# A second, wider rounding step and split constants in a fused AdaLN attention and ternary-weight FFN layer on eight cores

## The chip, the cores and the metric

The kernel runs on all 8 cores of one Trainium2 chip, one batch element to a core; the cores exchange nothing. The metric is the device time of the slowest core, in microseconds (us).

## The reference

One transformer layer with adaptive layer norm, for x of (8, 2048, 1024):

```python
mod = (_silu(c) @ wmod).reshape(8, 6, 1, -1)         # sa, ca, ga, sb, cb, gb
h = _layernorm(x) * (1 + ca) + sa
x = x + ga * attn(h)                                  # 16 heads, two softmax maps each
h = _layernorm(x) * (1 + cb) + sb
x = x + gb * ffn(h)

# attn: q, k rotated (cos, sin of the position), q scaled by 32 ** -0.5;
#       w = softmax(q1 k1) - lam * softmax(q2 k2); rms norm * subln_g * (1 - LAMBDA_INIT); @ Wo
# ffn:  gate = silu(bit(x, w_gate)); up = bit(x, w_up); bit(gate * up, w_down)
# bit(x, w) = einsum(act_quant(x), weight_quant(w))
# act_quant:    s = 127 / max(|x|) of the token; round(x * s) / s
# weight_quant: s = 1 / mean(|w|); clip(round(w * s), -1, 1) / s
```

## The kernel before

Everything is feature-major, (feature, token), with 128 features on the partitions; the token axis is cut into four stretches of 512 (`NQT = 4`, `QT = 512`). One straight program is issued to the five queues (TensorE `T`, VectorE `V`, ScalarE `SC`, GpSimd `G` for its DMAs, SyncE `SY` for its DMAs). Five counting semaphores order it: `pT`, `pV`, `pS` are raised by the three compute engines, `dS` and `dG` by the DMAs of SyncE and GpSimd. `p.wait(engine, label, sem)` makes the engine wait for **everything counted on that semaphore up to this point of the program**, and is left out where the engine has already waited for so much. Since VectorE waits in this way for its own results, dependent VectorE instructions run strictly one behind the other, and most engines take turns.

The stages, in order:

1. Small constants are loaded by SyncE, then `wmod` is read in 96 pieces by GpSimd and multiplied (L219 to L230). VectorE makes `capl1`, `gacol` and `gpcol` (L250 to L272). SyncE has issued the loads of `costab` and `sintab` (L295, L297; 1 MB each) meanwhile, because these wait for `dS` alone.
2. Layer norm over x: eight loads of 1 MB into the single buffer `xcb` (L319), each behind a wait for all of VectorE so far, sums on TensorE, then a second pass over x that writes `h` (L383 to L389).
3. Projections q and k, 64 tiles of 128 x 512: eight matmuls (L414), ScalarE copies PSUM to `qraw` (L421), a rotation matmul (L424), a copy (L427), three VectorE instructions (L430 to L435). Then bounds on the scores from the norms of q and k (L451 to L517), where `g2` is multiplied by `SCAL` on two partitions (L472), and the projection v.
4. Attention: 4 token stretches x 8 pairs of heads x 16 key tiles. Each key tile is four score matmuls (L599 to L609), two `Exp` on ScalarE with `scale=SCAL` (L615, L617), and eight matmuls with the result (L623 to L644).
5. Ternary weights: each FFN weight is read twice by SyncE and written back as bf16 (L759 to L793).
6. FFN, a loop `tt` over the four token stretches. Within it: layer norm; the token maxima and from them the scales `gsc` and `usc`, 128 x 4 each (L951 to L957); activation quantisation into `xqt` (eight calls of `round_to`); gate and up over eight slices `isl` of 512 inner features, with weights loaded by GpSimd and `prod[tc]` written for the four blocks `tc` of 128 tokens (L976 to L1003); then, block by block, the quantisation of `prod[tc]` (L1008 to L1037); last the down projection, eight blocks of weights (L1063) and the output.

In the quantisation of `prod[tc]`, VectorE takes the row maximum (L1008) and three one-column instructions (L1011 to L1016), then for each of the eight slices `sj` of 512 a multiplication (L1022) and `round_to(pq1[:, ssl], vv5[:], 512)`, whose five instructions are a cast to int32 (L849), two comparisons (L851, L853), an addition (L856) and a subtraction (L859). After all eight slices TensorE transposes `pq1` in eight groups of four (L1030), and ScalarE copies each group out (L1037). The first multiplication of the next block waits for the last transpose, since `pq1` is a single buffer.

`round_to` is called 4 x 8 = 32 times for `xqt` and 4 x 4 x 8 = 128 times for `pq1`.

Of the kernel before, what the change touches and what calls it, by code (L numbers as in the profile page):

```python
# [10 lines left out]
F32 = mybir.dt.float32  # L11
# [17 lines left out]
NIC = INNER // 128  # L29
LAMBDA_INIT = 0.8 - 0.6 * math.exp(-0.3 * 12)  # L30
SCAL = 1.0 / math.sqrt(32.0)
EPS = 1e-5
THETA = 1e-4


def _host_constants():
# [58 lines left out]
def build_nc():  # L95
# [13 lines left out]
    for n, sh, dt in (  # L109
        ("costab", [128, S], F32), ("sintab", [128, S], F32),  # L110
        ("ptab", [128, 128], BF16), ("id128b", [128, 128], BF16),
        ("id128f", [128, 128], F32), ("negid2f", [2, 2], F32),
        ("onescolb", [128, 1], BF16), ("onescolf", [128, 1], F32),
        ("onesrowf", [1, 128], F32), ("onesrowb", [1, 128], BF16),
        ("selE", [128, 2], BF16), ("selO", [128, 2], BF16),
    ):
        dr[n] = nc.dram_tensor(n, sh, dt, kind="ExternalInput")
# [15 lines left out]
def _emit(nc, dr, es):  # L133
# [4 lines left out]
    def sb(name, shape, dt):  # L138
        return es.enter_context(nc.sbuf_tensor(name, shape, dt))
# [26 lines left out]
    lam11 = sb("lam11", [1, 1], F32)  # L166
    subgs = sb("subgs", [128, 1], F32)
    swcol = sb("swcol", [128, 3], F32)

    for dst, src in [(c_ptab, "ptab"), (c_idb, "id128b"), (c_idf, "id128f"),  # L170
                     (c_nid2, "negid2f"), (c_ocb, "onescolb"), (c_ocf, "onescolf"),
                     (c_orf, "onesrowf"), (c_orb, "onesrowb"), (c_selE, "selE"),
                     (c_selO, "selO"), (subgs, "subg")]:
        p.wait(SY, "y", "dS")
        p.inc(SY.dma_start(dst[:], ap(src)), "dS", 16)

    with ExitStack() as e1:
# [93 lines left out]
    p.wait(V, "v", "dS")  # L271
    p.inc(V.tensor_scalar_mul(gpcol[:], subgs[:], float(1.0 - LAMBDA_INIT)), "pV")  # L272

# [4 lines left out]
    with ExitStack() as em:  # L278
# [8 lines left out]
        with ExitStack() as eq:  # L287
# [6 lines left out]
            p.wait(SY, "y", "dS")  # L294
            p.inc(SY.dma_start(costab[:], ap("costab")), "dS", 16)  # L295
            p.wait(SY, "y", "dS")
            p.inc(SY.dma_start(sintab[:], ap("sintab")), "dS", 16)  # L297

            with ExitStack() as el:
                ql = lambda n, s_, d_: el.enter_context(nc.sbuf_tensor(n, s_, d_))  # L300
                xcb = ql("xcb", [128, S], F32)
                xb16 = ql("xb16", [128, QT], BF16)
                xsq = ql("xsq", [128, QT], BF16)
# [90 lines left out]
            with ExitStack() as er:  # L394
# [4 lines left out]
                for which, wname, dst in (("q", "wq", qf), ("k", "wk", kf)):  # L399
# [6 lines left out]
                    for oc in range(NCH):  # L406
                        for ts in range(NQT):
# [12 lines left out]
                            p.wait(SC, "s", "pT")  # L420
                            p.inc(SC.copy(qraw[:], ps_), "pS")  # L421
                            ps2 = pb1[:, 512 * (ts % 2):512 * (ts % 2 + 1)]
# [15 lines left out]
            with ExitStack() as en:  # L438
# [7 lines left out]
                for d in range(NDUO):  # L446
                    for ts in range(NQT):
# [106 lines left out]
        with ExitStack() as ea:  # L554
# [27 lines left out]
            for qt in range(NQT):  # L582
# [8 lines left out]
                for d in range(NDUO):  # L591
# [5 lines left out]
                    for kt in range(NKC):  # L597
# [19 lines left out]
                        p.inc(SC.activation(eBb[:], pb1[:], AF.Exp, scale=float(SCAL),  # L617
                                            bias=mT[d][:, 2 * kt + 1:2 * kt + 2]),
# [184 lines left out]
    with ExitStack() as ef:  # L803
# [42 lines left out]

        def round_to(dst_ap, src_ap, n):
            p.wait(V, "v", "pV")
            p.inc(V.tensor_copy(t32[:, 0:n], src_ap), "pV")  # L849
            p.wait(V, "v", "pV")  # L850
            p.inc(V.scalar_tensor_tensor(cb1[:, 0:n], t32[:, 0:n], 0.5, src_ap,  # L851
                                         ALU.add, ALU.is_le), "pV")
            p.inc(V.scalar_tensor_tensor(cb2[:, 0:n], t32[:, 0:n], -0.5, src_ap,  # L853
                                         ALU.add, ALU.is_ge), "pV")
            p.wait(V, "v", "pV")
            p.inc(V.tensor_tensor(rr5[:, 0:n], t32[:, 0:n], cb1[:, 0:n], ALU.add),  # L856
                  "pV")
# [3 lines left out]
        for tt in range(NQT):  # L861
# [144 lines left out]
            for tc in range(4):  # L1006
# [11 lines left out]
                for sj in range(8):  # L1018
# [103 lines left out]
```

How the kernel before makes its waits and increments, by code:

```python
    def wait(self, eng, lbl, sem, val=None):  # L82
        v = self.c[sem] if val is None else val
        if v <= self.lw.get((lbl, sem), 0):
            return
        eng.wait_ge(self.h[sem], v)
        self.lw[(lbl, sem)] = v
# [45 lines left out]
def _emit(nc, dr, es):  # L133
# [131 lines left out]
            p.inc(V.tensor_scalar_max(tabs[:], tabs[:], 0.25), "pV")  # L265
            p.inc(V.tensor_scalar(tsgn[:], src, 0.0, 2.0, ALU.is_ge, ALU.mult), "pV")
            p.wait(V, "v", "pV")
            p.inc(V.tensor_scalar_sub(tsgn[:], tsgn[:], 1.0), "pV")
            p.wait(V, "v", "pV")
            p.inc(V.tensor_mul(gacol[:, j:j + 1], tabs[:], tsgn[:]), "pV")
    p.wait(V, "v", "dS")
    p.inc(V.tensor_scalar_mul(gpcol[:], subgs[:], float(1.0 - LAMBDA_INIT)), "pV")
    if STOP_AFTER == "p2":
        G.wait_ge(p.h["dG"], p.c["dG"])
        p.barrier(ENGS)
        return
    with ExitStack() as em:
# [263 lines left out]
                    ins = V.tensor_scalar(  # L542
                        vt[tc][:, 64 * gp:64 * (gp + 1)],
                        vt[tc][:, 64 * gp:64 * (gp + 1)],
                        lTf[gp // 2][:, 2 * tc + gp % 2:2 * tc + gp % 2 + 1],
                        None, ALU.mult)
                p.inc(ins, "pV")
        p.barrier(ENGS)
        if STOP_AFTER == "qkv":
            G.wait_ge(p.h["dG"], p.c["dG"])
            return
        with ExitStack() as ea:
            q = lambda n, s_, d_: ea.enter_context(nc.sbuf_tensor(n, s_, d_))
# [174 lines left out]
    if STOP_AFTER == "attn":
        G.wait_ge(p.h["dG"], p.c["dG"])
        return
```

## Time and profile before

| what | value |
|---|---|
| three timed runs | 10661.24, 10669.81, 10670.37 us |
| median | 10669.81 us |
| the profiled execution's own time | 10667.83 us |
| its span, first to last instruction, slowest core (core 0) | 10666.4 us |
| spans of the eight cores | 10592.5 to 10666.4 us |
| TensorE matmul busy | 2865.8 us, 27% |
| VectorE (DVE) busy | 2367.1 us, 22%, 3442 instructions |
| ScalarE (ACT) busy | 1829.5 us, 17% |

The page gives the busy time of each engine and the chain of work that ended last, followed back from the last instruction. The other views used below group instructions by line and shape (busy time, mean duration of one, idle time in front of them), list them in order of time, give the busy time of a stretch, or list who waited for whom. PE is TensorE, DVE is VectorE, ACT is ScalarE, SPq is SyncE's queue, and L851 is line 851 of the kernel.

### The profile page before, as it was taken

To read this page: it belongs to the slowest core of one execution; us is meant where nothing else is said; L and a number is where in the kernel's file an instruction comes from. 1 tells how busy PE (TensorE), PEld (TensorE's weight loads), DVE (VectorE), ACT (ScalarE), POOL (GpSimd) and SP (SyncE) were. 2 spreads that over 40 slices of the span, in tenths; PEclk is the share of its full clock that TensorE was granted. 3 is DMA by queue.
4 is the path that set the end of the run, shared out by engine and by line. 5 is a ranking of instruction groups with operands and counts; after the bars stand their busy time and mean duration, and the time that the engine had idled before them with its cause. 6 is when DMAs were issued, how large, how long until landed. Compare 5 with 4: busy or idle time off the path is not lost.

```text
span 10666.4 us, 39091 instructions; the slowest of 8 cores (10592.5 to 10666.4 us)
## 1 busy us (share of the span) xinstructions
PE 2865.8 (27%) x12190; PEld 853.3 (8%) x12190; DVE 2367.1 (22%) x3442; ACT 1829.5 (17%) x2471; POOL 437.0 (4%) x748
## 2 busy tenths in 40 slices
PE   1214423333333333333300001213221312131213
PEld 0001111000000000000000000001000100010001
DVE  0032232112121122212133231051205020412031
ACT  0011122343334333343400000010000000000000
POOL 1000000000000000000000001100110001000100
PEclk9995556555555555555555556656665656565656
DMA  2220000000000000000034321101010101020001
GB/s 34 34 59 5 3 0 8 24 0 0 16 0 0 16 0 0 10 7 0 0 134 173 107 74 30 27 11 43 26 29 8 47 24 29 11 47 22 27 15 40
DMA packets 91898, 304.69 MB, mean 29 GB/s; under 512 B 17583, under 2 KB 30000, under 8 KB 83248
## 3 DMA queue, kind: packets, MB, share of 16 engines
q0 software_dynamic: 57984, 153.14, 6.0%
q1 hardware_dynamic: 33712, 149.05, 4.3%
q8 instruction: 103, 1.69, 0.1%
q14 instruction: 99, 0.81, 0.0%
HBM read 279.06 MB, written 41.94 MB: 30 GB/s over the span
## 4 chain that ended last, share of the span: by engine, by line
PE 27%; DMA 27%; DVE 20%; ACT 16%; issue 9%; DVEq 1%; ACTq 0%; POOLq 0%; SPq 0%; POOL 0%
DMA wgb<-wgq 7%; DMA wub<-wuq 7%; ACT eAb L615 5%; ACT eBb L617 5%; PE pz L623 3%; PE pz L1063 3%; PE pv L635 3%; DMA wdb<-wdq 3%; PE pb L992 3%; DMA wmodb<-wmod 3%; PE pb L599 3%; PE pb L995 2%; PE pb L414 2%; PE pv L641 2%; DVE r2a L693 2%
## 5 line engine op out<-in xcount | busy, mean ns | idle before, releaser
L992 PE MATMUL pb<-wgb,xqt 128*128 128x512 bf16 x1024 | 432.2, 422 | 1859.4 <-DMA wub<-wuq 1682.6
L615 ACT ACTIVATE eAb<-pb,mT 128x1024 bf16<-128x1024 f32 x512 | 569.9, 1113 | 1149.7 <-PE pb L609 1149.3
L623 PE MATMUL pz<-eAb,lT 128*1 128x512 bf16 x512 | 299.9, 586 | 1255.3 <-ACT eBb L617 1255.3
L650 DVE RECIPROCAL zr<-pz 128x512 f32<-128x512 f32 x32 | 107.4, 3357 | 2361.4 <-PE pv L644 2361.4
L1003 DVE SCALAR_TENSOR_TENSOR prod<-gsil,usc,pb 128x512 f32<-128x512 f32 x128 | 95.6, 747 | 2166.6 <-ACT gsil L1000 2166.6
L617 ACT ACTIVATE eBb<-pb,mT 128x1024 bf16<-128x1024 f32 x512 | 566.3, 1106 | 0.0
L1000 ACT ACTIVATE gsil<-pb,gsc 128x512 f32<-128x512 f32 x128 | 87.9, 687 | 2073.0 <-PE pb L995 2073.0
L995 PE MATMUL pb<-wub,xqt 128*128 128x512 bf16 x1024 | 430.1, 420 | 0.0
L1063 PE MATMUL pz<-pqT,wdb 128*128 128x512 bf16 x1024 | 289.5, 453 | 479.9 <-DMA wdb<-wdq 479.9
L599 PE MATMUL pb<-qf,kf 32*128 32x512 bf16 x512 | 306.8, 599 | 100.6 <-DVE pz L595 100.6
L635 PE MATMUL pv<-eAb,vt 128*64 128x512 bf16 x512 | 325.6, 636 | 0.0
L641 PE MATMUL pv<-eBb,vt 128*64 128x512 bf16 x512 | 324.6, 634 | 0.0
L638 PE MATMUL pv<-eAb,vt 128*64 128x512 bf16 x512 | 324.1, 633 | 0.0
L644 PE MATMUL pv<-eBb,vt 128*64 128x512 bf16 x512 | 323.1, 631 | 0.0
L414 PE MATMUL pb<-h,wbf 128*128 128x512 bf16 x512 | 226.8, 623 | 354.3 <-ACT h L389 128.0
L609 PE MATMUL pb<-qf,kf 32*128 32x512 bf16 x512 | 308.6, 603 | 0.0
L602 PE MATMUL pb<-qf,kf 32*128 32x512 bf16 x512 | 308.6, 603 | 0.0
L606 PE MATMUL pb<-qf,kf 32*128 32x512 bf16 x512 | 307.6, 601 | 0.0
L629 PE MATMUL pz<-eBb,lT 128*1 128x512 bf16 x512 | 300.5, 587 | 0.0
L626 PE MATMUL pz<-eAb,lT 128*1 128x512 bf16 x512 | 299.0, 584 | 0.0
L632 PE MATMUL pz<-eBb,lT 128*1 128x512 bf16 x512 | 299.0, 584 | 0.0
L992 PEld LDWEIGHTS pb<-wgb,xqt 128*128 128x128 bf16 x1024 | 108.9, 106 | 2057.6 <-issue 1973.6
(267 smaller groups left out, 5514.5 us busy)
## 6 DMA issues: line engine op xcount, KB each, us to landing
wfp<-wg SPq DMA_DIRECT2D x16, 2048.0 KB
wfp<-wu SPq DMA_DIRECT2D x16, 2048.0 KB
wfp<-wd SPq DMA_DIRECT2D x64, 512.0 KB
wgb<-wgq POOLq DMA_DIRECT2D x256, 128.0 KB, 2.7
wub<-wuq POOLq DMA_DIRECT2D x256, 128.0 KB, 2.7
wdb<-wdq POOLq DMA_DIRECT2D x32, 1024.0 KB, 8.9
xcb<-x SPq DMA_DIRECT2D x16, 1024.0 KB
wmodb<-wmod POOLq DMA_DIRECT2D x96, 128.0 KB, 2.9
```

The lines of the kernel that those rows point to most:

```text
L414: ins = T.matmul(ps_, wbf[:, 1024 * kc + 128 * oc: 1024 * kc + 128 * (oc + 1)], hch[kc][:, sl_], start=(kc == 0), stop=(kc == NCH - 1))
L599: T.matmul(pb0[:, 0:512], kf[d][0:32, 128 * kt:128 * (kt + 1)], qf[d][0:32, QT * qt:QT * (qt + 1)], start=True, stop=True, tile_position=( ...
L615: SC.activation(eAb[:], pb0[:], AF.Exp, scale=float(SCAL), bias=mT[d][:, 2 * kt:2 * kt + 1])
L617: p.inc(SC.activation(eBb[:], pb1[:], AF.Exp, scale=float(SCAL), bias=mT[d][:, 2 * kt + 1:2 * kt + 2]), "pS")
L623: T.matmul(pz[0:1, :], lT[d][:, 2 * kt:2 * kt + 1], eAb[:, 0:512], start=first, stop=last, tile_position=(0, 0))
L635: T.matmul(pv0[0:64, :], vt[kt][:, 128 * d:128 * d + 64], eAb[:, 0:512], start=first, stop=last, tile_position=(0, 0))
L638: T.matmul(pv0[64:128, :], vt[kt][:, 128 * d:128 * d + 64], eAb[:, 512:1024], start=first, stop=last, tile_position=(0, 64), skip_group_ch ...
L641: T.matmul(pv1[0:64, :], vt[kt][:, 128 * d + 64:128 * (d + 1)], eBb[:, 0:512], start=first, stop=last, tile_position=(0, 0))
L644: p.inc(T.matmul(pv1[64:128, :], vt[kt][:, 128 * d + 64:128 * (d + 1)], eBb[:, 512:1024], start=first, stop=last, tile_position=(0, 64), s ...
L992: T.matmul(gp_, xqt[kc][:, 128 * tc:128 * (tc + 1)], wgb[:, 512 * kc:512 * (kc + 1)], start=(kc == 0), stop=(kc == NCH - 1))
L995: ins = T.matmul(up_, xqt[kc][:, 128 * tc:128 * (tc + 1)], wub[:, 512 * kc:512 * (kc + 1)], start=(kc == 0), stop=(kc == NCH - 1))
L1063: ins = T.matmul(pz[:, :], wdb[:, 128 * ic:128 * (ic + 1)], pqT[ic][:], start=(ic == 0), stop=(ic == NIC - 1))
```

## The change

The constants 1 - LAMBDA_INIT, SCAL and 1/127 and the tables cos and sin are split into a float32 value and a float32 remainder, and both parts are applied; SCAL moves from the two `Exp` to the copy that writes `qraw` for q, as a per-partition scale `scalc`; and the `round_to` calls that write `pq1` get two further steps, with offsets 9/2 and 3/2, ahead of the step with offset 1/2.

```diff
@@ loads
+    p.inc(V.memset(scalc[:], SCAL_HI), "pV")
+    p.wait(V, "v", "pV")
+    p.inc(V.tensor_scalar_add(scalc[:], scalc[:], SCAL_LO), "pV")
...
-    p.inc(V.tensor_scalar_mul(gpcol[:], subgs[:], float(1.0 - LAMBDA_INIT)), "pV")
+    p.inc(V.tensor_scalar_mul(gpcol[:], subgs[:], OMLI_HI), "pV")
+    p.wait(V, "v", "pV")
+    p.inc(V.scalar_tensor_tensor(gpcol[:], subgs[:], OMLI_LO, gpcol[:],
+                                 ALU.mult, ALU.add), "pV")
...
             p.wait(SY, "y", "dS")
-            p.inc(SY.dma_start(costab[:], ap("costab")), "dS", 16)
-            p.wait(SY, "y", "dS")
-            p.inc(SY.dma_start(sintab[:], ap("sintab")), "dS", 16)
...
+                p.wait(SY, "y", "dS")
+                p.inc(SY.dma_start(costab[:], ap("costab_hi")), "dS", 16)
+                p.wait(SY, "y", "dS")
+                p.inc(SY.dma_start(xcb[:], ap("costab_lo")), "dS", 16)
+                p.wait(V, "v", "dS")
+                p.inc(V.tensor_tensor(costab[:], costab[:], xcb[:], ALU.add), "pV")
+                p.wait(SY, "y", "dS")
+                p.wait(SY, "y", "pV")
+                p.inc(SY.dma_start(sintab[:], ap("sintab_hi")), "dS", 16)
+                p.wait(SY, "y", "dS")
+                p.inc(SY.dma_start(xcb[:], ap("sintab_lo")), "dS", 16)
+                p.wait(V, "v", "dS")
+                p.inc(V.tensor_tensor(sintab[:], sintab[:], xcb[:], ALU.add), "pV")
@@ projections q, k
-                            p.inc(SC.copy(qraw[:], ps_), "pS")
+                            if which == "q":
+                                p.inc(SC.activation(qraw[:], ps_, AF.Copy,
+                                                    scale=scalc[:, 0:1]), "pS")
+                            else:
+                                p.inc(SC.copy(qraw[:], ps_), "pS")
...
-                    p.wait(V, "v", "pV")
-                    p.inc(V.tensor_scalar_mul(g2[0:2, 4:5], g2[0:2, 4:5],
-                                              float(SCAL)), "pV")
@@ attention: the same for eBb
-                        SC.activation(eAb[:], pb0[:], AF.Exp, scale=float(SCAL),
+                        SC.activation(eAb[:], pb0[:], AF.Exp,
@@ round_to
-        def round_to(dst_ap, src_ap, n):
+        def round_to(dst_ap, src_ap, n, wide=False):
             p.wait(V, "v", "pV")
             p.inc(V.tensor_copy(t32[:, 0:n], src_ap), "pV")
             p.wait(V, "v", "pV")
-            p.inc(V.scalar_tensor_tensor(cb1[:, 0:n], t32[:, 0:n], 0.5, src_ap,
+            if wide:
+                anchor = t32
+                for J in (9.0, 3.0):
+                    p.inc(V.scalar_tensor_tensor(cb1[:, 0:n], anchor[:, 0:n], J / 2,
+                                                 src_ap, ALU.add, ALU.is_le), "pV")
+                    p.inc(V.scalar_tensor_tensor(cb2[:, 0:n], anchor[:, 0:n], -J / 2,
+                                                 src_ap, ALU.add, ALU.is_ge), "pV")
+                    p.wait(V, "v", "pV")
+                    p.inc(V.scalar_tensor_tensor(tf5[:, 0:n], cb1[:, 0:n], J,
+                                                 anchor[:, 0:n], ALU.mult, ALU.add),
+                          "pV")
+                    p.wait(V, "v", "pV")
+                    p.inc(V.scalar_tensor_tensor(tf5[:, 0:n], cb2[:, 0:n], -J,
+                                                 tf5[:, 0:n], ALU.mult, ALU.add),
+                          "pV")
+                    p.wait(V, "v", "pV")
+                    anchor = tf5
+            else:
+                anchor = t32
...
@@ scales of the tokens
-            p.inc(V.tensor_scalar_mul(gsc[:], gsc[:], -1.0 / 127.0), "pV")
-            p.inc(V.tensor_scalar_mul(usc[:], usc[:], -1.0 / 127.0), "pV")
+            for j in range(4):
+                p.inc(V.tensor_copy(m2c[:, j:j + 1], gsc[:, j:j + 1]), "pV")
+                p.inc(V.tensor_copy(s2c[:, j:j + 1], usc[:, j:j + 1]), "pV")
+            p.wait(V, "v", "pV")
+            p.inc(V.tensor_scalar_mul(gsc[:], gsc[:], -C127_HI), "pV")
+            p.inc(V.tensor_scalar_mul(usc[:], usc[:], -C127_HI), "pV")
+            p.wait(V, "v", "pV")
+            for j in range(4):
+                p.inc(V.scalar_tensor_tensor(gsc[:, j:j + 1], m2c[:, j:j + 1],
+                                             -C127_LO, gsc[:, j:j + 1],
+                                             ALU.mult, ALU.add), "pV")
+                p.inc(V.scalar_tensor_tensor(usc[:, j:j + 1], s2c[:, j:j + 1],
+                                             -C127_LO, usc[:, j:j + 1],
+                                             ALU.mult, ALU.add), "pV")
@@ quantisation of prod
-                    round_to(pq1[:, ssl], vv5[:], 512)
+                    round_to(pq1[:, ssl], vv5[:], 512, wide=True)
```

## Rows read from the trace of the kernel before

**Rows 1.** The page: span, and the chain that ended last by engine.

```profile
span 10666.4 us, 39091 instructions; the slowest of 8 cores (10592.5 to 10666.4 us)
...
PE 27%; DMA 27%; DVE 20%; ACT 16%; issue 9%; DVEq 1%; ACTq 0%; POOLq 0%; SPq 0%; POOL 0%
```

**Rows 2.** Windows: start:end, length, busy (count) of PE, PEld, DVE, ACT, POOL, PEclk.

```profile
6997.00:7165.00 168.00, 14.01 (x96) 8.30 (x96) 129.10 (x200) 18.55 (x96) 0.00 (x0) 0.51 0.00 0
```

**Rows 3.** Timeline of one slice of the `prod` quantisation: start, duration, engine, line.

```profile
7003.09 0.49 DVE L1022 TENSOR_SCALAR vv<-prod,s2c 128x512 f32<-128x512 f32 x1 [0.18 <-DVE s2c L1016]
7003.68 0.43 DVE L849 CAST t<-vv 128x512 int32<-128x512 f32 x1
7004.22 0.69 DVE L851 SCALAR_TENSOR_TENSOR cb<-t,vv 128x512 f32<-128x512 int32 x1
7004.83 0.68 DVE L853 SCALAR_TENSOR_TENSOR cb<-t,vv 128x512 f32<-128x512 int32 x1
7005.61 0.69 DVE L856 TENSOR_TENSOR rr<-t,cb 128x512 f32<-128x512 int32 x1
7006.41 0.69 DVE L859 TENSOR_TENSOR pq<-rr,cb 128x512 bf16<-128x512 f32 x1
```

**Rows 4.** VectorE by line and form: busy us, mean ns, idle before.

```profile
L851 DVE SCALAR_TENSOR_TENSOR cb<-t,vv 128x512 f32<-128x512 int32 x160 | 110.7, 692 | 17.4 <-DVE t L849 0.9
...
L793 DVE SCALAR_TENSOR_TENSOR wqn<-wfp,nhcol,d 128x4096 bf16<-128x4096 f32 x16 | 71.8, 4484 | 1.7
...
L793 DVE SCALAR_TENSOR_TENSOR wqn<-wfp,nhcol,d 128x1024 bf16<-128x1024 f32 x32 | 41.1, 1285 | 3.3
...
L898 DVE SCALAR_TENSOR_TENSOR rbr<-mur,rar 1x512 f32<-1x512 f32 x4 | 2.7, 679 | 7.1 <-ACT rar L896 7.1
```

**Rows 5.** VectorE's waits from 7000 to 7200: total us, times, longest.

```profile
DVE vv L1022 <- PE pm L1030: 20.4, 3, 6.8
DVE cb L851 <- DVE t L849: 0.9, 2, 0.5
```

**Rows 6.** Timeline at the start of the layer norm.

```profile
499.99 0.15 DVE L272 TENSOR_SCALAR gpcol<-subgs 128x1 f32<-128x1 f32 x1
500.28 39.55 SPq L319 DMA_DIRECT2D xcb<-x  x4
505.60 0.43 DVE L326 CAST xb<-xcb 128x512 bf16<-128x512 f32 x1 [5.47 <-DMA xcb<-x]
```

**Rows 7.** Timeline of the token scales in the first stretch.

```profile
6392.56 0.15 DVE L951 TENSOR_TENSOR gsc<-mtok,swcol 128x1 f32<-128x1 f32 x1
6392.63 0.15 DVE L953 TENSOR_TENSOR usc<-mtok,swcol 128x1 f32<-128x1 f32 x1
6392.88 0.17 DVE L956 TENSOR_SCALAR gsc<-gsc 128x4 f32<-128x4 f32 x1
```

**Rows 8.** ScalarE by line and form: busy us, mean ns, idle before.

```profile
L421 ACT CAST qraw<-pb 128x512 bf16<-128x512 f32 x64 | 37.4, 585 | 416.6 <-PE pb L414 416.6
...
L717 ACT ACTIVATE t<-pb,gacol 128x512 f32<-128x512 f32 x32 | 22.0, 687 | 116.0 <-PE pb L712 116.0
```

**Rows 9.** Timeline of the scaling of `g2`.

```profile
1353.57 0.14 DVE L470 TENSOR_REDUCE g<-g 2x1 f32<-2x4 f32 x1
1353.82 0.14 DVE L472 TENSOR_SCALAR g<-g 2x1 f32<-2x1 f32 x1
```

**Rows 10.** TensorE by line: busy us, mean ns, idle before.

```profile
L992 PE MATMUL pb<-wgb,xqt 128*128 128x512 bf16 x1024 | 432.2, 422 | 1859.4 <-DMA wub<-wuq 1682.6 <-DVE prod L1003 176.8
...
L635 PE MATMUL pv<-eAb,vt 128*64 128x512 bf16 x512 | 325.6, 636 | 0.0
...
L414 PE MATMUL pb<-h,wbf 128*128 128x512 bf16 x512 | 226.8, 623 | 354.3 <-ACT h L389 128.0 <-DVE qf L435 95.9 <-DVE kf L435 95.6
```

**Rows 11.** Line 992: duration in ns, smallest/median/largest.

```profile
L992 PE MATMUL pb<-wgb,xqt x1024: 376/379/635, 6449.4 to 10273.1; 128*128 128x512 bf16 x171
```

More of the change, by code:

```diff
@@ L30 @@
 LAMBDA_INIT = 0.8 - 0.6 * math.exp(-0.3 * 12)
-SCAL = 1.0 / math.sqrt(32.0)
+LI_HI = float(np.float32(LAMBDA_INIT))
+LI_LO = float(np.float32(LAMBDA_INIT - LI_HI))
+OMLI = 1.0 - LAMBDA_INIT
+OMLI_HI = float(np.float32(OMLI))
+OMLI_LO = float(np.float32(OMLI - OMLI_HI))
+SCAL = 1.0 / math.sqrt(32.0)
+SCAL_HI = float(np.float32(SCAL))
+SCAL_LO = float(np.float32(SCAL - SCAL_HI))
+C127 = 1.0 / 127.0
+C127_HI = float(np.float32(C127))
+C127_LO = float(np.float32(C127 - C127_HI))
 EPS = 1e-5
@@ L40, in _host_constants @@
     ang = np.arange(S, dtype=np.float64)[None, :] * freq[:, None]
-    c["costab"] = np.cos(ang).astype(np.float32)
-    c["sintab"] = np.sin(ang).astype(np.float32)
+    for nm, tab in (("costab", np.cos(ang)), ("sintab", np.sin(ang))):
+        hi = tab.astype(np.float32)
+        lo = (tab - hi.astype(np.float64)).astype(np.float32)
+        c[nm + "_hi"] = hi
+        c[nm + "_lo"] = lo
     P = np.zeros((128, 128), np.float32)
@@ L109, in build_nc @@
     for n, sh, dt in (
-        ("costab", [128, S], F32), ("sintab", [128, S], F32),
+        ("costab_hi", [128, S], F32), ("costab_lo", [128, S], F32),
+        ("sintab_hi", [128, S], F32), ("sintab_lo", [128, S], F32),
         ("ptab", [128, 128], BF16), ("id128b", [128, 128], BF16),
@@ L167, in _emit @@
     subgs = sb("subgs", [128, 1], F32)
+    scalc = sb("scalc", [128, 1], F32)
     swcol = sb("swcol", [128, 3], F32)
@@ L614, in _emit @@
                         p.wait(SC, "s", "pT")
-                        SC.activation(eAb[:], pb0[:], AF.Exp, scale=float(SCAL),
+                        SC.activation(eAb[:], pb0[:], AF.Exp,
                                       bias=mT[d][:, 2 * kt:2 * kt + 1])
-                        p.inc(SC.activation(eBb[:], pb1[:], AF.Exp, scale=float(SCAL),
+                        p.inc(SC.activation(eBb[:], pb1[:], AF.Exp,
                                             bias=mT[d][:, 2 * kt + 1:2 * kt + 2]),
@@ L825, in _emit @@
         rr5 = q("rr5", [128, 512], F32)
+        tf5 = q("tf5", [128, 512], F32)
         wgb = q("wgb", [128, 4096], BF16)
@@ L850, in round_to @@
             p.wait(V, "v", "pV")
-            p.inc(V.scalar_tensor_tensor(cb1[:, 0:n], t32[:, 0:n], 0.5, src_ap,
+            if wide:
[18 more added lines that the diff above has]
+            p.wait(V, "v", "pV")
+            p.inc(V.scalar_tensor_tensor(cb1[:, 0:n], anchor[:, 0:n], 0.5, src_ap,
                                          ALU.add, ALU.is_le), "pV")
-            p.inc(V.scalar_tensor_tensor(cb2[:, 0:n], t32[:, 0:n], -0.5, src_ap,
+            p.inc(V.scalar_tensor_tensor(cb2[:, 0:n], anchor[:, 0:n], -0.5, src_ap,
                                          ALU.add, ALU.is_ge), "pV")
             p.wait(V, "v", "pV")
-            p.inc(V.tensor_tensor(rr5[:, 0:n], t32[:, 0:n], cb1[:, 0:n], ALU.add),
+            p.inc(V.tensor_tensor(rr5[:, 0:n], anchor[:, 0:n], cb1[:, 0:n], ALU.add),
                   "pV")
@@ L955, in _emit @@
             p.wait(V, "v", "pV")
-            p.inc(V.tensor_scalar_mul(gsc[:], gsc[:], -1.0 / 127.0), "pV")
-            p.inc(V.tensor_scalar_mul(usc[:], usc[:], -1.0 / 127.0), "pV")
+            for j in range(4):
[4 more added lines that the diff above has]
+            p.inc(V.tensor_scalar_mul(usc[:], usc[:], -C127_HI), "pV")
+            p.wait(V, "v", "pV")
+            for j in range(4):
[5 more added lines that the diff above has]
+                                             ALU.mult, ALU.add), "pV")
             p.wait(T, "t", "pV")
```

## The prediction

> **What bounds the kernel now.** I read the page first, for the chain that ended last [rows 1]. No engine leads it: matmuls, DMAs, VectorE and ScalarE hold 27, 27, 20 and 16% of the span. That is what a program of turns looks like, and it says that an instruction put on any engine lengthens the run by its own length, unless it stands beside a longer wait. So the question for each edit is what runs beside it.
>
> Most of the diff sits in the quantisation of `prod`, so the second view is the stretch of the first of its four passes [rows 2]. In 168 us VectorE is busy for 129.1 us with 200 instructions, TensorE for 14.0, ScalarE for 18.6, and no DMA moves. The reader is to see that this stretch belongs to VectorE alone. The third view, the same stretch in order of time [rows 3], shows how VectorE spends a slice: six instructions of 512 columns, one behind the other. The fourth, its waits [rows 5], shows that it stops for somebody else only three times, 6.8 us each, at the block boundaries, for the transposes of the block before. Behind the last block everything (the transposes, the scales, the loads of `wdb`) waits for VectorE. So the stretch is as long as VectorE's instructions plus 20.4 us of waits, and what is added to a slice comes out at the end in full.
>
> **The wide rounding.** It is used in the 128 calls that write `pq1`. Each call gets two passes of four `scalar_tensor_tensor` of 128 x 512: two comparisons, of which the second has no wait in front of it, and two updates of `tf5`, each behind a wait for VectorE's own last result. What such an instruction costs, start to start, is read from the slice [rows 3]. From the first comparison to the second, 0.61 us (4.83 - 4.22). From the second to an instruction that waits for it, 0.79 (7005.61 - 7004.83, rounded times). From one dependent instruction to the next, 0.80 (7006.41 - 7005.61). A pass is then 0.61 + 0.79 + 0.80 + 0.80 = 3.00 us, the last term being from the second update to whatever follows. A slice takes 7006.41 + 0.80 - 7003.09 = 4.12 us now and 10.12 after. 128 calls x 6.00 = 768 us.
>
> Two of these forms are not in the trace. The updates and the second pass read only float32, the rows of the slice read one int32 source. The int32 form takes 692 ns [rows 4]. The only all-float32 `scalar_tensor_tensor` of 512 columns with an immediate scalar is on one partition, 679 ns (L898). On 128 partitions there is L793, with a column as scalar: 1285 ns at 1024 and 4484 at 4096, so 1.04 ns an element, the rate of an instruction that gets no speed-up from float32. I take 692. The lower bound is that of the 512-column instruction with a single source, the cast, 0.43 us and 0.53 to the next [rows 3]: 0.35 + 3 x 0.53 = 1.94 a pass, 3.88 a call, 497 us in all. The upper bound is a line through L793's two rows, 1285 - 512 x 1.04 = 752 ns, 0.06 more for each of eight, and no overlap within a pair of comparisons, 0.18 more for each of two: 0.84 a call more, 108 us, 876 in all.
>
> There is a further small term. Some VectorE instructions start about 0.36 us late with nothing to wait for but the result just in front of them: the two of L851 wait for L849 for 0.9 us together [rows 5], where a wait of this kind ordinarily leaves 0.11 (7004.22 - 7003.68 - 0.43). I take one such gap in 70 to 80 instructions, an estimate from these two and one more behind L1022 over the 200 instructions of [rows 2]. With 1024 new instructions that is 14 x 0.36 = 5 us; from 0 to 10 is open. It looks like the fetching of the program, which no row shows. The Trainium skill, Runtime: NRT & Kernel Launch, section Instruction fetch mechanics, says that crossing a block of instructions is mostly hidden in a straight program; by that this term would be about 0 and the sum 5 us less. The trace does not bear this out fully, with its 0.36 us gaps.
>
> **The tables.** Before, both tables land while `wmod` is multiplied. After, `costab_hi` and `costab_lo` still do, since they wait for `dS` alone. But `xcb` is then the buffer of the remainder, so VectorE's addition, which stands behind `gpcol` in its queue, must end before SyncE issues `sintab_hi`, then `sintab_lo`, and VectorE's second addition must end before the first load of x. All of this lies between `gpcol` and the load of x, where nothing else runs. Queued behind SyncE's new wait are all eight loads of x, and all of the layer norm waits for these. A load of 1 MB into `xcb` takes 505.60 - 500.28 = 5.32 us from issue to the instruction that uses it [rows 6]. An addition of 128 x 2048 float32 is 692 + 1536 x 1.04 = 2290 ns [rows 4], with 0.1 for the wait 2.4. The second instruction of `gpcol` adds 0.26, as small dependent ones do (6392.88 - 6392.63 = 0.25) [rows 7]. Sum: 0.26 + 2.4 + 5.32 + 5.32 + 2.4 = 15.7 us. With loads of 4.3 or 7.3 us it would be 14 or 20.
>
> **The token scales.** Per stretch of tokens 16 instructions of one column are added ahead of the transposition that everything waits for, with two waits. Independent ones start 0.07 us apart, one behind a wait 0.25 [rows 7]: 2 x (0.25 + 7 x 0.07) = 1.5 us, four times 6. If none of them overlapped, 16 x 0.15 + 0.2 gives four times 2.6, 10.
>
> **SCAL.** The copy to `qraw` becomes an activation with a column as scale for the 32 tiles of q. The plain copy takes 585 ns, the same width with a column as scale (L717) 687 [rows 8]. TensorE waits for it in every tile, so 32 x 0.102 = 3.3 us on the path. The Trainium skill, ScalarE: Activation LUTs, section What ACT_TABLE_LOAD costs, gives about 93 ns for each column operand, which would make 3.0 us; the measured difference decides. The multiplication of `g2` goes, with its wait: 1353.82 - 1353.57 = 0.25 us, eight times -2.0 [rows 9]. The `Exp` lose an immediate and stay as long; if an immediate cost something, 1024 of them would show it, but float scale and default are both an immediate here, so 0. The two instructions that make `scalc` lie under VectorE's first idle time, while SyncE still loads the small constants; uncovered they would be 0.3 us.
>
> **The sum.** 768 + 5 + 15.7 + 6 + 3.3 - 2 = 796 us. The profiled execution took 10667.8 us (span 10666.4), which gives 11463.8; the median of the runs shown is 2.0 us above it, so I forecast 11466 us against 10669.8, a ratio of 1.0746. A measurement of this kernel tells about 0.2%, 21 us, from no change.
>
> **Rivals.**
>
> *The float32 forms are cheap.* If an all-float32 `scalar_tensor_tensor` ran as fast as a cast, the rounding would cost 497 instead of 768 and the time be 11195. If only three of four such terms did, somewhere between. L793's rate per element speaks against it, and so does L859, two float32 sources, as long as the int32 rows in [rows 3]. 4%.
>
> *They are dear.* In-place updates of `tf5` or missing overlap cost up to 108 us more: up to 11574. For it speaks only that the in-place form with a multiplication first is not in the trace. 7% for anything over 11510.
>
> *TensorE's clock gives it back.* This is the rival on the other side. A 512-column matmul takes 379 ns at the full clock and 635 at half [rows 11], and start to start half the clock costs 512/1.2 - 512/2.4 = 213 ns, by the two levels 1.2 and 2.4 GHz. Attention is all at half (636) and so, nearly, is L414 (623) [rows 10]. At the full clock attention would save 512 key tiles x 4 slots x 0.213 = 436 us, L414 96% of 512 x 0.213 = 105, gate and up 17% of 2048 = 74 (L992 stands for both), the down projection and the many short ones between the stages some 265 (an estimate, from about 1250 such slots at 0.213): together 880. If the change shifted the stages so that the clock rose everywhere, the time would be 11466 - 880 = 10586, faster by 0.8%. It decides only when over 775 of these 880 come back, so attention alone (11030) is not enough. Against it: what the edits leave between matmuls in attention and the projections is the same or longer, and in the stretch that gets longer the granted clock is 0.51 already [rows 2], so the down projection behind it starts at the low clock as before. 1%.
>
> *The edit is hidden or does nothing.* If the added rounding lay beside something, only the other 28 us would stay: 10698, slower by 0.26%, and without the table loads as well, no change. The one cover in sight is the wait for transposes, 6.8 us per block; but the added instructions stand behind that wait, not within it. 1%.
>
> **How the numbers follow.** The forecast's own case has 87%. Its range takes in the small terms at their ends (-12 to +20) and a start-to-start distance of the new instructions up to 0.02 us off (1024 of them, 20 us): 11425 to 11510. That leaves out both price rivals and the two others, 13% together, so it is the range that I give. Slower by over 0.2% has 98%, within 0.2% 1%, faster 1%.
>
> **What would show it.** In the profile after, VectorE has 1024 new instructions of 692 ns under the comparison and update lines, some 708 us more busy time; the stretch of [rows 2] is 168 + 192 = 360 us long, and the waits for the transposes are still 6.8 us. The layer norm's first load of x is issued near 516. L421 is split into 585 and 687 ns. The matmuls of attention and their clock are unchanged. The forecast is wrong if the new lines have a mean other than 692, if dependent instructions are further apart than 0.80, or if the clock of some stage moves.

## The result and the profile after

| | before | after |
|---|---|---|
| median | 10668.56 us (8 runs, 10661.24 to 10674.76) | 11447.9 us (8 runs, 11434.91 to 11463.4) |
| ratio | | 1.073, 95% interval 1.0718 to 1.0742 |
| span of core 0 | 10666.4 us | 11435.6 us |

The kernel became 779 us slower; 796 were forecast. The page of the profile after is taken on core 4. VectorE's part of the chain has gone from 20 to 25% of the span [rows 1], with 4527 instructions instead of 3442:

```profile
span 11444.6 us, 40859 instructions; the slowest of 8 cores (11375.1 to 11444.6 us)
...
PE 25%; DMA 25%; DVE 25%; ACT 15%; issue 9%; DVEq 1%; ACTq 0%; POOLq 0%; another core or an unknown queue 0%; SPq 0%; POOL 0%
```

The same slice as in [rows 3], in the timeline of core 4 (start, duration, engine, line), from the cast to the first comparison of the last step:

```profile
7042.50 0.43 DVE L882 CAST t<-vv 128x512 int32<-128x512 f32 x1
7043.04 0.69 DVE L887 SCALAR_TENSOR_TENSOR cb<-t,vv 128x512 f32<-128x512 int32 x1
7043.65 0.68 DVE L889 SCALAR_TENSOR_TENSOR cb<-t,vv 128x512 f32<-128x512 int32 x1
7044.44 0.69 DVE L892 SCALAR_TENSOR_TENSOR tf<-cb,t 128x512 f32<-128x512 f32 x1
7045.23 0.69 DVE L896 SCALAR_TENSOR_TENSOR tf<-cb,tf 128x512 f32<-128x512 f32 x1
7046.03 0.69 DVE L887 SCALAR_TENSOR_TENSOR cb<-tf,vv 128x512 f32<-128x512 f32 x1
7046.64 0.68 DVE L889 SCALAR_TENSOR_TENSOR cb<-tf,vv 128x512 f32<-128x512 f32 x1
7047.43 0.69 DVE L892 SCALAR_TENSOR_TENSOR tf<-cb,tf 128x512 f32<-128x512 f32 x1
7048.22 0.69 DVE L896 SCALAR_TENSOR_TENSOR tf<-cb,tf 128x512 f32<-128x512 f32 x1
7049.02 0.69 DVE L904 SCALAR_TENSOR_TENSOR cb<-tf,vv 128x512 f32<-128x512 f32 x1
```

A pass takes 7046.03 - 7043.04 = 2.99 us, and the second 7049.02 - 7046.03 the same. The reader is to see that the float32 forms that the trace before did not hold cost what the int32 forms do, and stand as far apart.

The windows of core 0 for the first quantisation of `prod` and the down projection behind it (start:end, length, busy of PE, PEld, DVE, ACT, POOL, PEclk, DMA share, GB/s; PEld is TensorE's loading of weights), and VectorE's waits in the first of them:

```profile
7031.00:7422.00 391.00, 22.62 (x138) 12.46 (x138) 306.05 (x466) 25.42 (x129) 1.70 (x1) 0.50 0.01 3
7422.00:7628.00 206.00, 76.73 (x256) 29.29 (x256) 11.04 (x16) 5.50 (x8) 16.39 (x15) 0.64 0.19 56
```

```profile
DVE vv L1087 <- PE pm L1095: 20.4, 3, 6.8
...
DVE vv L1087 <- DVE pq L912: 0.5, 1, 0.5
DVE tf L896 <- DVE tf L892: 0.5, 1, 0.5
```

The same two stretches before, with the same ends (the longer form of [rows 2], which stopped at 7165):

```profile
6998.00:7199.00 201.00, 22.59 (x138) 12.44 (x138) 134.31 (x209) 25.41 (x129) 1.70 (x1) 0.50 0.03 6
7199.00:7411.00 212.00, 73.60 (x256) 28.55 (x256) 11.04 (x16) 5.50 (x8) 16.37 (x15) 0.66 0.23 55
```

VectorE holds 171.7 us more (306.05 against 134.31) and 257 more instructions, 256 of them those of the passes, the waits for the transposes are still 20.4 us [rows 5], and the stretch is 190 us longer. The two waits of 0.5 us for VectorE's own last result are late starts of the kind that the prediction counted. The second pair of lines holds something that was not forecast: the down projection is 6 us shorter. From the first start of each stage on core 0, taken line by line from the two traces of this measurement:

```
stage                                     before      after   difference
start to first use of x                    505.6      527.5      +21.9
layer norm                                 288.2      288.5       +0.3
projections q, k                           541.4      540.8       -0.6
bounds on the scores                       448.8      448.0       -0.8
projection v                               130.2      132.5       +2.3
attention                                 3494.5     3493.5       -1.0
ternary weights                            909.3      917.3       +8.0
4 x norm, token scales, xqt                533.3      539.3       +6.0
4 x gate and up                           2192.6     2188.6       -4.0
4 x quantisation of prod                   806.5     1568.4     +761.9
4 x down projection                        816.0      791.2      -24.8
span                                     10666.4    11435.6     +769.2
```

The row of the quantisation is not the rounding alone. It ends with the first matmul of the down projection, and that waits for the first load of `wdb` in its stretch, from its issue by GpSimd (POOL) on. In the first stretch before, and then after:

```profile
7190.13 1.70 POOL L1058 DMA_DIRECT2D wdb<-wdq  x1 [218.99 <-PE pv L1050]
...
7199.41 9.36 PE L1063 MATMUL pz<-pqT,wdb 128*128 128x512 bf16 x32 [9.90 <-DMA wdb<-wdq]
```

```profile
7414.58 1.70 POOL L1123 DMA_DIRECT2D wdb<-wdq  x1 [409.43 <-PE pv L1115]
...
7422.24 8.35 PE L1128 MATMUL pz<-pqT,wdb 128*128 128x512 bf16 x32 [8.28 <-DMA wdb<-wdq]
```

The issue stands 9.28 us ahead of the matmul before and 7.66 after. From the first multiplication of a stretch (L1022, L1087) to the end of its last subtraction (L859, L912), VectorE takes 672.4 us in all four stretches before and 1439.5 after: 767.1 us more, the same on all eight cores within 0.2. The part behind that, up to the first matmul, is 5.1 us shorter.

### The profile page after: what moved, and what is told of

Its sections match the earlier page's. It is cut to its first block, busy times and chain, and to the rows that moved or that the text cites. A ratio compares the mean times of both kernels' runs of the same rounds, so it can differ in the third digit from the quotient of the medians.

```text
span 11444.6 us, 40859 instructions; the slowest of 8 cores (11375.1 to 11444.6 us)
## 1 busy us (share of the span) xinstructions
PE 2872.0 (25%) x12096; PEld 855.6 (7%) x12190; DVE 3061.0 (27%) x4527; ACT 1832.7 (16%) x2471; POOL 437.0 (4%) x748
## 4 chain that ended last, share of the span: by engine, by line
PE 25%; DMA 25%; DVE 25%; ACT 15%; issue 9%; DVEq 1%; ACTq 0%; POOLq 0%; another core or an unknown queue 0%; SPq 0%; POOL 0%
DMA wgb<-wgq 6%; DMA wub<-wuq 6%; ACT eAb L647 5%; ACT eBb L649 5%; PE pz L1128 3%; PE pz L655 3%; PE pv L667 3%; DMA wmodb<-wmod 2%; PE pb L631 2%; PE pb L1057 2%; PE pb L1060 2%; DMA wdb<-wdq 2%; PE pb L445 2%; PE pv L673 2%; DVE r2a L725 2%
## 5 line engine op out<-in xcount | busy, mean ns | idle before, releaser
L655 PE MATMUL pz<-eAb,lT 128*1 128x512 bf16 x512 | 300.0, 586 | 1255.7 <-ACT eBb L649 1255.7
L1095 PE MATMUL pm<-c_idb,pq 128*128 128x128 bf16 x512 | 74.8, 299 | 1441.5 <-DVE pq L912 1327.9
L1102 ACT CAST pqT<-pm 128x128 bf16<-128x128 f32 x512 | 99.3, 280 | 1417.3 <-PE pm L1095 1417.1
L667 PE MATMUL pv<-eAb,vt 128*64 128x512 bf16 x512 | 325.5, 636 | 0.0
```

What stands on the lines that cost most here:

```text
L655: T.matmul(pz[0:1, :], lT[d][:, 2 * kt:2 * kt + 1], eAb[:, 0:512], start=first, stop=last, tile_position=(0, 0))
L667: T.matmul(pv0[0:64, :], vt[kt][:, 128 * d:128 * d + 64], eAb[:, 0:512], start=first, stop=last, tile_position=(0, 0))
```

## The experiments

Twelve kernels ran, in three groups. Each is compared with the kernel before on its own chip, whose median was 10631.76 us for e1 to e4, 10630.57 for e5 to e8 and 10603.22 for e9 to e12, so ratios and differences carry over from one group to another, and times do not. The trace of the kernel before belongs to none of the three groups but to the measurement of the result, with a median of 10668.56 us. A stage length of an experiment set against it therefore holds a difference between the measurements as well: gate and up, which no experiment edits, are 30 to 63 us shorter on core 0 in all twelve traces, and the down projection of e12, which leaves `wdb` alone, is 6.0 us shorter over its four stretches. Where such a difference matters, two kernels of one chip are compared below. The stages that begin with a matmul are taken here from the weight load in front of it, since 24 of the 1024 matmul records of L1063 are absent in the traces of the experiments on core 0, and all weight loads are there.

**e1, the wide rounding alone.** The kernel before with the wide branch of `round_to`, as in the change, and `tf5`.

```diff
+        tf5 = q("tf5", [128, 512], F32)
...
-                    round_to(pq1[:, ssl], vv5[:], 512)
+                    round_to(pq1[:, ssl], vv5[:], 512, wide=True)
```

> The kernel before with the wide rounding alone: the two passes of offsets 9/2 and 3/2 in the 128 calls for pq1 and the buffer tf5; no split constants, no split tables. Theory 1 (the added time is VectorE's, 128 x 6.0 us, all of it at the end): before + 761 to 773, that is about 11434; each of the four quantisation stretches 190 us longer, the small stages unchanged. What shows in the profile after the change as a shorter down projection (loads of wdb landing in 7.6 instead of 8.9 us) should then show here as well if the rounding or its buffer causes it, 25 us less, 11410. Rival (split tables, scale column and token scales carry a share of the change beyond 28 us): 11350 or less.

Measured: 11404.86 us, ratio 1.0727 (1.0711 to 1.0743), 773 us over before, and that is the whole of the change's ratio. On core 0 the four quantisation stretches are 191.3 to 192.9 us longer. The down projection is within 5 us of before in each stretch, and `wdb` lands in 9.0 us. So neither the rounding nor its buffer of 2 KB makes the loads of `wdb` faster.

**e2, everything but the wide rounding.** The changed kernel, and `pq1` written as before.

```diff
-                    round_to(pq1[:, ssl], vv5[:], 512, wide=True)
+                    round_to(pq1[:, ssl], vv5[:], 512)
```

> The changed kernel with the pq1 calls of round_to as before (one step with offset 1/2); the split constants and tables, the scale column, the token scales and the buffer tf5 stay. Theory 1: before + 28 us from the small parts (tables 16, token scales 6, scale column 3, g2 -2, and up to 5 more), 10697. If the shorter down projection comes from where buffers or tables lie and not from the rounding, it is kept here: wdb lands in about 7.6 us, the down projection is some 6 us shorter per stretch of tokens, and the time is about 10675. If it comes from the longer rounding, wdb lands in 8.9 us again and the time is near 10697.

Measured: 10632.17 us, ratio 1.0002 (0.9993 to 1.0012): no change, where the small parts had been put at 28 us. `wdb` lands in 7.7 us on core 0, and the down projection is 8.1, 5.6, 2.3 and 6.1 us shorter than in the trace before. The mean of the eight cores, on the chip of this group, is 792.6 us for the four down projections in e2 and 811.0 in e1. The small parts cost something, and something that came with them gives as much back. The lines of the DMA view (size, median us from issue to landing) for before, the changed kernel (core 4), e1 and e2 (core 0):

```profile
wdb<-wdq POOLq DMA_DIRECT2D x32, 1024.0 KB, 8.9
```

```profile
wdb<-wdq POOLq DMA_DIRECT2D x32, 1024.0 KB, 7.6
```

```profile
wdb<-wdq POOLq DMA_DIRECT2D x32, 1024.0 KB, 9.0
```

```profile
wdb<-wdq POOLq DMA_DIRECT2D x32, 1024.0 KB, 7.7
```

**e3, one wide pass instead of two.** The same result is computed wherever the cast is off by at most one and a half.

```diff
-                for J in (9.0, 3.0):
+                for J in (3.0,):
```

> The changed kernel with one wide pass (offset 3/2) instead of two; it computes the same result wherever the cast is off by at most one and a half. Theory 1 (each pass is four instructions on the path, 3.0 us a call): half of the rounding's cost goes, 380 to 384 us less than the changed kernel, 11066. Rival (a fixed cost of the first float32 pass, or waits that grow with the second): the two passes cost unequal amounts, more than 20 us away from 11066.

Measured: 11024.74 us, ratio 1.0369 (1.0352 to 1.0386), 393 us over before. The changed kernel's ratio on this chip is 776 us, so one pass less gives 383 back. The four quantisation stretches of core 0 are 94.7 to 94.9 us longer than before, half of the 189 to 191 of the changed kernel, and VectorE's part of them is 384.1 us longer in all, half of 767.1: the passes cost the same. No fixed cost of the branch shows.

**e4, rounding by adding and subtracting 12582912.0.** On the kernel before, as the case in which VectorE gets shorter.

```diff
+MAGIC = 12582912.0
...
-                round_to(xqt[ci][:], vv5[:], 512)
+                p.wait(V, "v", "pV")
+                p.inc(V.tensor_scalar(xqt[ci][:], vv5[:], MAGIC, MAGIC,
+                                      ALU.add, ALU.subtract), "pV")
...
                     p.inc(V.tensor_scalar(vv5[:], prod[tc][:, ssl],
-                                          s2c[:, tc:tc + 1], None, ALU.mult), "pV")
-                    round_to(pq1[:, ssl], vv5[:], 512)
+                                          s2c[:, tc:tc + 1], MAGIC,
+                                          ALU.mult, ALU.add), "pV")
+                    p.wait(V, "v", "pV")
+                    p.inc(V.tensor_scalar_sub(pq1[:, ssl], vv5[:], MAGIC), "pV")
```

> The kernel before, with the rounding done by adding and subtracting 12582912.0 in float32: for pq1 a multiply-and-add and a subtraction (two instructions with a single source instead of six), for xqt the multiplication and one add-and-subtract (two instead of six). Theory 1: the quantisation of prod falls from 4.12 to about 1.12 us a slice, 128 x 3.0 = 384 us less and some 3 us of gaps. In the quantisation of xqt the 24 us saved per stretch of tokens are hidden, since the first 16 loads of gate and up weights take 50 us beside it: nothing. Time about 10282. Rival: the loads are not what ends there, and 4 x 24 us more come out: 10186. If these instructions ran at one element a cycle like the two-source ones (0.69 us), a slice would take 1.6 us and the time be 10345.

Measured: 10253.74 us, ratio 0.9645 (0.9631 to 0.9659), 378 us less, where 387 had been expected. The timeline of core 0 shows a slice of two instructions:

```profile
6991.04 0.49 DVE L1025 TENSOR_SCALAR vv<-prod,s2c 128x512 f32<-128x512 f32 x1 [0.38 <-DVE s2c L1019]
6991.64 0.43 DVE L1029 TENSOR_SCALAR pq<-vv 128x512 bf16<-128x512 f32 x1
6992.17 0.49 DVE L1025 TENSOR_SCALAR vv<-prod,s2c 128x512 f32<-128x512 f32 x1
```

6992.17 - 6991.04 = 1.13 us instead of 4.12, and the quantisation stretches are 94.9 to 96.6 us shorter. The stage with `xqt`, which lost 24 us of VectorE's work too, is only 0.1 to 1.5 us shorter. TensorE's wait ahead of gate and up, in e4 and in the kernel before, says why:

```profile
PE pb L998 <- DMA wub<-wuq: 51.2, 1, 51.2
```

```profile
PE pb L992 <- DMA wub<-wuq: 51.4, 1, 51.4
```

In both the weight loads end last. Work of VectorE beside them costs nothing, as expected.

**e5, an unused column ahead of the later buffers.** In the change `scalc` is such a column, allocated ahead of `swcol`. The allocator moves everything behind it up by 32 bytes.

```diff
     subgs = sb("subgs", [128, 1], F32)
+    scalc = sb("scalc", [128, 1], F32)
```

> The kernel before with one more buffer of one column, scalc, allocated ahead of swcol and never used. It moves every later buffer up by 32 bytes in a partition (wdb from byte 211936 to 211968). Theory A (the shorter down projection of the changed kernel comes from where wdb lies against a 64-byte boundary: before and in the kernel with the wide rounding alone it starts 32 bytes behind one, in the changed kernel on one): wdb lands in 7.6 us as in the changed kernel, the down projection is 6 us shorter per stretch of tokens, and the time is 20 to 28 us below before. Theory B (it comes from where wdq lies in HBM, which the two tables move by 2 MB): wdb lands in 8.9 us, same time as before.

Measured: 10604.99 us, ratio 0.9975 (0.9965 to 0.9985), 26 us less, from a buffer that nothing uses. `wdb` lands in 7.7 us on core 0 and 7.5 on core 5; on core 0 the down projections are 5.7, 5.5, 5.1 and 6.4 us shorter than in the trace before.

**e6, two more tables in HBM.** The other candidate, since the split tables also move `wdq` in HBM.

```diff
-        ("costab", [128, S], F32), ("sintab", [128, S], F32),
+        ("costab", [128, S], F32), ("costab_lo", [128, S], F32),
+        ("sintab", [128, S], F32), ("sintab_lo", [128, S], F32),
```

> The kernel before with two more input tensors of 1 MB in HBM, which nothing reads; all buffers on the core lie where they lay. Theory A (place of wdb on the core): wdb lands in 8.9 us, same time. Theory B (place of wdq in HBM): wdb lands in 7.6 us, 20 to 28 us below before.

Measured: 10634.8 us, ratio 1.0001 (0.9991 to 1.001), and `wdb` in 9.1 us on core 0. It is the place on the core. e5 and e6 ran on the same chip: as a mean of the eight cores, the four down projections take 793.7 us in e5 and 820.6 in e6, and the four quantisation stretches, which end with the first load of `wdb`, 801.5 and 807.3.

**e7, e4 and e5 together.**

> The rounding by adding and subtracting 12582912.0, with the extra column buffer of e5. Theory A (place of wdb): the gains add, 10253.7 of e4 less 20 to 28, a ratio near 0.962 and wdb in 7.6 us. Theory B: the ratio of e4, 0.9645.

Measured: 10221.68 us, ratio 0.9617 (0.9603 to 0.963). The gains add; this is the fastest version found, 409 us below before.

**e8, the wide passes for `xqt` too.** The same instructions, where a DMA stands beside them.

```diff
-                round_to(xqt[ci][:], vv5[:], 512)
+                round_to(xqt[ci][:], vv5[:], 512, wide=True)
```

> The changed kernel with the two wide passes in the 32 calls for xqt too, which lie beside the first 16 loads of gate and up weights (50 us from the first issue, against 34.5 us of quantisation now). Theory 1 (an added VectorE instruction costs its length only where no longer wait stands beside it): of 8 x 6.0 = 48 us per stretch the first 16 are hidden, 32 come out, 128 us over the changed kernel in all, a ratio to before near 1.085. Rival (what is added on VectorE always comes out in full): 192 us, ratio 1.091.

Measured: 11548.77 us, ratio 1.0865 (1.085 to 1.088). The interval leaves out 1.091. On core 0 the four stages with `xqt` are 30.5, 30.3, 30.7 and 31.1 us longer than in the changed kernel, not 48. The wait ahead of gate and up has changed hands (e8, core 0, TensorE's waits: us in total, times, longest):

```profile
PE pb L1060 <- DVE xqt L912: 83.0, 1, 83.0
```

Before it was the load of `wub`; now VectorE ends last. The first 17 us of each 48 were hidden, and the rest came out. The whole ratio says less than these stages: it is 142 us over the changed kernel where 128 were expected, and the ternary weights, which nobody edited, are 21 us longer in e8's trace than in that of the changed kernel (937.8 against 916.4, mean of eight cores). Why is open.

**e9 to e11, where `wdb` has to lie.** Each is the kernel before with an unused buffer: `padw` in e9, the same with 24 columns in e11, and `scalc` with 16 columns in e10.

```diff
+        padw = q("padw", [128, 8], F32)     
         wdb = q("wdb", [128, 4096], BF16)
...
+    scalc = sb("scalc", [128, 16], F32)
```

> The kernel before with an unused buffer of 32 bytes a partition directly ahead of wdb: wdb moves from byte 211936 to 211968, and only t5 and t6, behind it, move too. If wdb's place alone counts, the ratio of e5 comes again (0.9975), wdb lands in 7.6 us. If the 32 bytes in e5 worked through another buffer (wgb, wub, pq1, all moved there), wdb lands in 8.9 us and the time is that of before.

> As e5, but the unused buffer takes 64 bytes a partition more than it should: every later buffer moves up by 64 bytes, and wdb to 212000, again 32 bytes behind a 64-byte boundary. If the offset against such a boundary counts: 8.9 us and the time of before. If any shift of the buffers helps: 7.6 us, ratio 0.9975.

> As e9 with 96 bytes ahead of wdb: it starts at 212032, on a multiple of 64 that is none of 128. If a multiple of 64 is enough: 7.6 us, ratio 0.9975. If it takes one of 128 or 256 (211968 and 214016 are both multiples of 256): more than 7.6 us, up to 8.9.

Measured, with the start of `wdb` in a partition as the allocator gives it:

| kernel | start of wdb | modulo 256 | wdb lands, core 0 | ratio (95%) |
|---|---|---|---|---|
| before | 211936 | 224 | 8.9 us | |
| e1 | 213984 | 224 | 9.0 | |
| e5 | 211968 | 0 | 7.7 | 0.9975 (0.9965 to 0.9985) |
| e9 | 211968 | 0 | 7.6 | 0.998 (0.9971 to 0.9989) |
| e10 | 212000 | 32 | 8.8 | 1.002 (1.0011 to 1.0029) |
| e11 | 212032 | 64 | 8.5 (8.7 on cores 3 and 5) | 0.9998 (0.9989 to 1.0007) |
| changed kernel | 214016 | 0 | 7.7 | |

e9 moves no other buffer of weight and has e5's effect, so it is `wdb` alone. My theory in e5, a multiple of 64, falls with e11: 64 is not enough. A multiple of 256 is; whether one of 128 would be was not tried. e9 ran on the chip of e10 and e12, and the mean of eight cores for its four down projections is 791.1 us, against 811.2 and 811.3. e10 is slower than before by 0.2% (19 us) with the same landing time. Its trace can't say why: the execution that was traced took 10603.38 us, no more than the kernel before, while the median of e10 is 10622.16. That stays open.

**e12, the split tables alone.**

```diff
+                p.inc(SY.dma_start(costab[:], ap("costab_hi")), "dS", 16)
...
+                p.inc(SY.dma_start(xcb[:], ap("costab_lo")), "dS", 16)
...
+                p.inc(V.tensor_tensor(costab[:], costab[:], xcb[:], ALU.add), "pV")
...
+                p.wait(SY, "y", "pV")
+                p.inc(SY.dma_start(sintab[:], ap("sintab_hi")), "dS", 16)
...
+                p.inc(SY.dma_start(xcb[:], ap("sintab_lo")), "dS", 16)
```

> The kernel before with the split tables alone: four loads, two additions of 128 x 2048, the wait for VectorE ahead of sintab_hi. wdb stays at 211936. Theory (the prediction's term): the stretch from gpcol to the first load of x is 15.4 us longer, nothing else moves, before + 15.4, ratio 1.0014. Rival (the loads meet those of the other cores or are hidden by them): outside 10 to 20 us.

Measured: 10621.36 us, ratio 1.0017 (1.0008 to 1.0026), 18 us, from 9 to 28. That agrees with 15.4, and the time holds it no closer. The trace does: from `gpcol` to the first load of x it is 14.4 to 17.1 us on the eight cores, against 0.29 in e9 to e11 on the same chip.

## Why the prediction was right, step by step

**The wide rounding** was right in mechanism and size. Forecast 3.00 us a pass, measured 2.99. Forecast 768 us and 5 of gaps, measured 767.1 for VectorE's part of the four stretches. (The 761.9 of the table holds the 5.1 us that the loads of `wdb` gained as well.) It comes out in full, since nothing stands beside it (e1), and each pass costs the same (e3). The price of an unseen form, taken from its nearest row, was the 692 ns chosen, and neither bound. The rival of cheap float32 forms and that of dear ones are both shown wrong by the timeline after.

**The gaps** are a mis-sized term: 5 us forecast for 14 more starts that are 0.36 us late. In VectorE's part of the four stretches, the traces hold 6 such starts before, in 816 instructions, and 12 after, in 1840, on every core: 6 more, 2.1 us. e1 holds 14. The typical slice grew from 4.113 to 10.089 us, and 128 x 5.976 + 2.1 is the measured 767.1. The forecast had taken its rate, one in 70 to 80, from 200 instructions, and three of the six late starts lie in these. The Trainium skill, Runtime: NRT & Kernel Launch, section Instruction fetch mechanics, says that crossing a block of instructions is mostly hidden. By that the term would be about 0, and the measured 2.1 us lies between this and the forecast. That the gaps are fetches at all, no run shows.

**The tables.** Forecast 15.7 us. In the timeline of core 0 after:

```profile
507.50 0.15 DVE L291 TENSOR_SCALAR gpcol<-subgs 128x1 f32<-128x1 f32 x1
507.76 0.16 DVE L293 SCALAR_TENSOR_TENSOR gpcol<-subgs,gpcol 128x1 f32<-128x1 f32 x1
507.87 2.29 DVE L325 TENSOR_TENSOR s_costab<-s_costab,xcb 128x2048 f32<-128x2048 f32 x1
510.25 0.33 SPq L328 DMA_DIRECT2D s_sintab<-sintab_hi  x1
515.07 0.33 SPq L330 DMA_DIRECT2D xcb<-sintab_lo  x1
520.11 2.29 DVE L332 TENSOR_TENSOR s_sintab<-s_sintab,xcb 128x2048 f32<-128x2048 f32 x1 [9.95 <-DMA xcb<-sintab_lo]
522.54 0.33 SPq L350 DMA_DIRECT2D xcb<-x  x1
```

From `gpcol` to the load of x it is 522.54 - 507.50 = 15.04 us, against 500.28 - 499.99 = 0.29 before [rows 6]: 14.8, each piece as forecast and the loads 5 us instead of 5.32. On the eight cores this difference is 14.7 to 17.0 us. The other 7 us of the +21.9 lie ahead of `gpcol`, among the 96 loads of `wmod`, so the load of x is issued at 522.5 and not near 516. e1 and e4, which change nothing there, begin their layer norm 5.1 us later and 3.7 us earlier on core 0, so a few us either way are scatter there.

**The small instructions.** Token scales: forecast 6, measured +6.0. `g2`: forecast -2.0, measured -0.8 on core 0 and -1.5 to -2.0 on the other seven. The scale column, in the lines of ScalarE by form after:

```profile
L453 ACT ACTIVATE qraw<-pb,scalc 128x512 bf16<-128x512 f32 x32 | 22.0, 687 | 190.6 <-PE pb L445 184.9 <-remote 5.7
...
L456 ACT CAST qraw<-pb 128x512 bf16<-128x512 f32 x32 | 18.7, 585 | 226.1 <-PE pb L445 226.1
```

That is 687 against 585 ns, to the digit [rows 8], but the stage of the projections grew by -0.6 to +1.6 us on four cores, not by 3.3. At this size it can't be told from what the stage does by itself.

**What was missed** is a term, not a mechanism of the sum: the change also moves buffers. `scalc` puts `wdb` on a multiple of 256, its loads land 1.3 us sooner, and e5 measures this at 26 us. It explains e2 within its interval, 28 - 26 = 2 us against 0.4 measured. The prediction counted `scalc` as two instructions and never as a buffer that shifts others.

That 779 lies so near to 796 is in part luck, since errors of both signs met. On core 0 the forecast was too high by 6 us for the rounding with its gaps and by 30 for `wdb` (24.8 in the down projection, 5.1 in the wait ahead of it). It was too low by 6 at the start, and by 8.0 in the ternary weights, which nobody edited and which are 3.5 to 15.0 us longer on all eight cores; no run explains these. The smaller stages make up the rest.

Why do 32 loads that are 1.3 us faster (42 us) give 25 us in the down projection? The waits are shorter by all of it. 5.1 us of that stand ahead of the first matmuls and are counted with the quantisation. The rest is met by slower matmuls. The lines of TensorE by line (busy us, mean ns, idle before), before and after, core 0:

```profile
L1063 PE MATMUL pz<-pqT,wdb 128*128 128x512 bf16 x1024 | 289.5, 453 | 479.9 <-DMA wdb<-wdq 479.9
```

```profile
L1128 PE MATMUL pz<-pqT,wdb 128*128 128x512 bf16 x1024 | 298.3, 463 | 438.1 <-DMA wdb<-wdq 438.1
```

The idle time falls by 41.8 us, the mean matmul goes from 453 to 463 ns, and the granted clock of the first down projection from 0.66 to 0.64 in the windows above: in e5 and e9 the mean is 463 and 469 ns as well, with 450 and 454 in e10 and e11, where the loads stay slow. The same holds within one chip: 463 in e5 against 454 in e6. Ten nanoseconds on 1024 matmuls is some 10 of the 12 us that are left; the remaining 2 were not followed. That the shorter waits lower the clock is argued from these figures, not shown by an experiment.

**The clock rival** did not happen: attention is 1.0 us shorter on core 0, 8.6 longer on core 4, and its matmuls (L635, L667) last 635 ns against 636. One sign that the prediction named for being wrong did appear, a clock that moves in some stage: that of the down projection fell from 0.66 to 0.64. It cost some 10 us instead of giving time back, and the buffer behind it was in no rival. **Hidden work** did not happen in the quantisation of `prod`; that it can happen is shown by e4 and e8 in the stage of `xqt`.

## What to carry to other kernels

Price an added instruction by its distance start to start in the trace, not by its duration, and ask first what ends last beside it: the same two passes cost 6.0 us a call behind nothing and 3.9 us a call (31 of 48 us in eight) beside weight loads that end later. Count a new buffer as an edit to every buffer allocated behind it, and before the small terms of a sum are believed, compare the landing times of the large loads. A rounding that is built of comparisons is worth replacing: e7 takes 3.8% off the kernel before.

## What the runs showed of the hardware

Loads into SBUF in pieces of 256 bytes depend on where the destination starts. `wdb` is filled by 1 MB loads, whose pieces are 128 bf16 values each. They land in 7.4 to 7.8 us with the buffer on a multiple of 256 bytes and in 8.5 to 9.1 us at 32, 64 or 224 behind one (the changed kernel, e1, e5, e6, e9 to e12; cores 0, 3, 4 and 5). The loads of `wgb`, in pieces of 1024 bytes, take 2.5 to 2.7 us in all of these kernels, although e5 and e10 move `wgb` by 32 and 64 bytes. The Trainium skill, DMA: Bandwidth & Descriptors, section How a descriptor splits into AXI transactions, states that when a descriptor does not start on a 256-byte boundary, its first transaction starts at the boundary below, and the bytes before the start are fetched unused and still cost beats. It speaks of reads. These runs agree for the destination, where a piece of 256 bytes off the boundary would touch two blocks. That this is the mechanism is argued from the figures, not shown.

A two-source VectorE instruction on float32 takes 692 ns for 128 x 512 whether one source is int32 or both are float32, and whether or not it writes over its own source (L896). With a single float32 source and bf16 out it takes 427 (e4).

In the quantisation stretches, about one VectorE instruction in 130 to 155 starts 0.36 us later than the others do behind the same kind of wait: 6 in 816 before, 12 in 1840 after, 14 in 1840 in e1.
